# Attention rounds of four key tiles of one head, score tiles on TensorE's row halves, PSUM banks shared by stage

### What does this kernel compute?

```python
def attn(e, attn_w, attn_b, out_w, out_b):
    qkv = (e @ attn_w.T + attn_b).reshape(b, n, 16, 192).transpose(0, 2, 1, 3)
    q, k, v = split(qkv, 3)
    scores = einsum('bhki,bhqi->bhkq', k, q) / 8
    scores = where(arange(n)[:, None] <= arange(n)[None, :], scores, -10000.0)
    probs = softmax(scores, axis=2)
    out = einsum('bhkq,bhkl->bhql', probs, v).transpose(0, 2, 1, 3).reshape(b, n, 1024)
    return out @ out_w.T + out_b

def ffn(x):
    s = einsum('btd,dm->btm', x, Win) + bin_          # m: 64
    h = relu(s[..., None] * W1 + b1)                  # 16 inner
    g = einsum('btmh,mh->btm', h, W2) + b2
    return einsum('btm,md->btd', g, Wout) + bout

x = x + attn(layernorm(x))
x = x + ffn(layernorm(x))
```

### What was edited?

- A round is one head and four key tiles. Even key tiles are on rows 0 to 63 and odd ones on rows 64 to 127. For this each head's queries must be in both halves (`s_qx`, two DMA copies per head pair), and the keys are written to a staging tile and copied into place (four DMA copies per head pair). All of these go into SyncE's queue: 6 x 8 x 16 = 768.
- The last round of a head is its diagonal block: its four tiles (512, 384, 256 and 128 columns) are packed in two slots, so its exponentials have 896 and 384 columns. Before, a diagonal pair of heads had exponentials of 1024, 768, 512 and 256.
- `psO` takes one bank. The freed one goes to `psS`: 6 banks, of which the last two are a third score slot in stages of group 3 (chains then have one bank), and chain banks 2 and 3 elsewhere.
- The first half of a stage's layer norm is a stage earlier; some chains and side tasks (`LXR`, `XB`, `V`, `QK` 3, statistics) change places.
- GpSimd waits for the first stage's transposes after loading the first `wqk` and the first `wv`, ahead of all other weights.
- `s_s` lies in a buffer of `s_xln`.

```diff
 def rounds_of(i):
     nkt = 4 * (i % NG + 1)
-    return [(i, u, k0, k0 == 0, k0 + 2 == nkt) for u in range(NP) for k0 in range(0, nkt, 2)]
+    return [(i, h, k0, k0 == 0, k0 + 4 == nkt) for h in range(NH) for k0 in range(0, nkt, 4)]
+def slot_place(diag, j):
+    if not diag:
+        return (0, 0, 512), (512, 0, 512)
+    return ((0, 0, 512), (512, 128, 384)) if j == 0 else ((256, 256, 256), (512, 384, 128))
...
-        after(first, ("LS", nx, 0, 0), ("LS", nx, 0, 1), ("LR", nx, 0, 0))
...
+            after(lead + 5, ("LX", nx + 1, 0, 0), ("LX", nx + 1, 1, 0))
+            first_half(nx + 1, len(C) - 6)
...
+SLOTS = (2, 2, 2, 3)
...
-            while spent < pace * acted - PART * MM_US / 2:
+            while spent < pace * acted - PART * MM_US / 2 and not stop:
...
+                stop = SLOTS[i % NG] == 3 and not at
...
-        psS = st.enter_context(nc.psum_tensor("psS", [128, 2048], F32))
-        psO = st.enter_context(nc.psum_tensor("psO", [128, 1024], F32))
-        psF = [st.enter_context(nc.psum_tensor(f"psF{i}", [128, 512], F32)) for i in range(2)]
+        psS = st.enter_context(nc.psum_tensor("psS", [128, 3072], F32))
+        psO = st.enter_context(nc.psum_tensor("psO", [128, 512], F32))
+        psF0 = st.enter_context(nc.psum_tensor("psF", [128, 512], F32))
+        psF = [psF0[:, :], psS[:, 2048:2560], psS[:, 2560:3072]]
...
+            if s.kind == "S":
+                third = SLOTS[s.i % NG] == 3
+                for j in range(2):
+                    ring = [k for k in range(3) if k < 2 or (third and not open_ & {1, 2})]
+                    k = min(ring, key=lambda r: slot_used[r])
...
-                    f = 0 if ended[0] <= ended[1] else 1
+                    f = min([b for b in range(1 if third else 3) if b not in open_], key=lambda b: ended[b])
...
+                elif s.kind == "QK" and s.c1 == 8:
+                    out_of_psum(w, s[:4])
+                    if s.b:
...
+                        for hd in range(2):
+                            for par in range(2):
+                                e.dma_start(dst[64 * par:64 * par + 64, :, hd, :],
+                                            src[64 * hd:64 * hd + 64, :, par, :]).then_inc(k_in[u % 2], 16)
+                    else:
+                        c = slice(u * QB, (u + 1) * QB)
+                        e.dma_start(s_qx[0:64, c], s_q[64:128, c]).then_inc(q_in[u % 2], 16)
+                        e.dma_start(s_qx[64:128, c], s_q[0:64, c]).then_inc(q_in[u % 2], 16)
...
-                        if a:
-                            w.wait_ge(expd, 2 * a - 1 + j)
-                        for hi in range(2):
-                            lo, o = 64 * hi, j * 1024 + hi * 512
-                            mm = e.matmul(psS[:, o + c0:o + 512],
-                                          s_k[lo:lo + 64, u * T + kt * 128:u * T + (kt + 1) * 128],
-                                          s_q[lo:lo + 64, u * QB + c0:(u + 1) * QB],
+                    w.wait_ge(q_in[u % 2], 32 * (4 * i + u // 2 + 1))
+                    w.wait_ge(k_in[u % 2], 64 * (4 * i + u // 2 + 1))
+                    for j in range(2):
+                        if after_exp[a, j]:
+                            w.wait_ge(expd, after_exp[a, j])
...
+                        ko = u * T + (k0 + 2 * j + hd) * 128
+                        for half in range(2):
+                            col, q0, nq = slot_place(diag, j)[half]
+                            lo = 64 * half
+                            o = slot[a, j] * 1024 + col
+                            q = s_q if half == hd else s_qx
+                            mm = e.matmul(psS[:, o:o + nq], s_k[lo:lo + 64, ko:ko + 128],
+                                          q[lo:lo + 64, u * QB + q0:u * QB + q0 + nq],
                                           start=True, stop=True, skip_group_check=True)
...
+                    if unit >= 2:
                         w.wait_ge(ct_in[unit % 2], 16 * (unit // 2))
...
             wqk(0)
             wv(0)
+            for k in range(2):
+                w.wait_ge(xt_in[k], 32)
             for u in range(1, 4):
                 wqk(u)
```

More of the change, by code:

```diff
@@ L61, in tokens @@
         lead = len(C)
-        for r in range(2):
-            chain("BR", 0, r, 0)
     elif i < nst:
@@ L80, in tokens @@
                 chain("QK", nx, u, k)
+    if has_n:
+        for t in range(2):
+            chain("V", nx, t, 0)
     sc = len(C)
@@ L84, in tokens @@
     if has_n:
-        for t in range(4):
+        for t in range(2, 4):
             chain("V", nx, t, 0)
+        for k in range(2):
+            chain("QK", nx, 3, k)
     if has_e:
@@ L92, in tokens @@
     if has_n:
-        for u in range(3, 7):
+        for u in range(4, 7):
             for k in range(2):
                 chain("QK", nx, u, k)
-    if has_n:
-        first = lead - (6 if has_e else 10)
-        mid = lead + 2
-        after(first, ("LS", nx, 0, 0), ("LS", nx, 0, 1), ("LR", nx, 0, 0))
[L101 to L106, removed]
+    if i == 0:
+        for r in range(2):
+            chain("BR", 0, r, 0)
@@ new lines, in first_half @@
+    def first_half(st, at):
+        after(at, ("LS", st, 0, 0), ("LS", st, 0, 1))
+        after(at + 2, ("LR", st, 0, 0))
+        after(at + 3, ("LN", st, 0, 0), ("LX", st, 2, 0))
+        after(at + 4, ("LN", st, 0, 1), ("LX", st, 3, 0))
+    if has_n:
+        if i == 0:
+            first_half(nx, lead - 12)
+        p = 1 if has_e else lead - 6
+        after(p, ("LS", nx, 0, 2))
+        after(p + 1, ("LS", nx, 0, 3))
+        after(p + 3, ("LR", nx, 0, 1))
+        after(lead - 1, ("T1", nx, 0, 0), ("T1", nx, 1, 0))
+        for t in (2, 3):
+            after(lead + 2 if has_e else lead - 1, ("LN", nx, 0, t), ("T1", nx, t, 0))
@@ L107, in tokens @@
         if nx + 1 < nst:
-            after(lead + 6, ("LX", nx + 1, 0, 0), ("LX", nx + 1, 1, 0))
+            after(lead + 5, ("LX", nx + 1, 0, 0), ("LX", nx + 1, 1, 0))
+            first_half(nx + 1, len(C) - 6)
     if has_e:
         for t in range(4):
-            after(max(lead - 5, 0) + t, ("XB", epi, t, 0))
+            after((1, 2, lead, lead + 1)[t] if has_n else 0, ("LXR", epi, t, 0))
+            for h in range(2):
+                after(max(lead - 1, 0) + 2 * t + h if has_n else 0, ("XB", epi, t, h))
@@ L112, in tokens @@
             after(op0 + 2 * t + 1, ("LS", epi, 1, t))
[L113 to L116, removed]
+        after(op0 + 5, ("LR", epi, 1, 0))
+        after(op0 + 6, ("LN", epi, 1, 0), ("T2", epi, 0, 0), ("LN", epi, 1, 1), ("T2", epi, 1, 0))
+        after(min(op0 + 9, sc - 1), ("LR", epi, 1, 1))
@@ L117, in tokens @@
+        after(min(op0 + 10, sc - 1), ("LN", epi, 1, 2), ("T2", epi, 2, 0), ("LN", epi, 1, 3), ("T2", epi, 3, 0))
         for j in range(8):
@@ L123 @@
 MM_US = 0.216
+SLOTS = (2, 2, 2, 3)
+EVEN = (1, 1, 0.5, 0.5)
 def round_us(r):
-    cols = [512 - 128 * max(0, kt - 4 * (r[0] % NG)) for kt in (r[2], r[2] + 1)]
-    return 0.256 + sum(cols) / 2400, sum(cols) / 128 * 0.058, 0.50 + sum(cols) / 600
+    even = EVEN[r[0] % NG]
+    if r[4]:
+        return 0.576, 10 * 0.029, 1.20 + even * 0.642
+    return 0.688, 16 * 0.029, 1.842
 def plan(nst):
@@ L201, in plan @@
                 nxt = flat[n + 1]
-                while any(c[:4] == ("QK", nxt[0], nxt[1], 1) for c in C[nc_:]):
+                while any(c[:4] == ("QK", nxt[0], nxt[1] // 2, 1) for c in C[nc_:]):
                     take_part()
                 add("S", nxt[0], n + 1)
-            while any(c[:4] == ("V", i, 3, r[1] // 4) for c in C[nc_:]):
+            while any(c[:4] == ("V", i, 3, r[1] // 8) for c in C[nc_:]):
                 take_part()
-            short = False
-            while spent < pace * acted - PART * MM_US / 2:
+            short = stop = False
+            while spent < pace * acted - PART * MM_US / 2 and not stop:
                 if not short and not at and take_short():
@@ L212, in plan @@
                     break
+                stop = SLOTS[i % NG] == 3 and not at
             add("A", i, n)
-            if r[4]:
-                add("CT", i, r[1])
+            if r[4] and r[1] % 2:
+                add("CT", i, r[1] // 2)
             n += 1
@@ L275, in build_program @@
         s_q = sb("s_q", [128, NP * QB], BF16)
+        s_qx = sb("s_qx", [128, NP * QB], BF16)
+        s_kst = [sb(f"s_kst{k}", [128, QB], BF16) for k in range(2)]
         s_xlnT = sb("s_xlnT", [128, 8 * QB], BF16)
@@ L295, in build_program @@
         s_rs = [sb(f"s_rs{i}", [128, 4], F32) for i in range(2)]
[L296 to L300 removed]
+        s_rc = [sb(f"s_rc{k}", [128, 4], F32) for k in range(2)]
+        psS = st.enter_context(nc.psum_tensor("psS", [128, 3072], F32))
+        psO = st.enter_context(nc.psum_tensor("psO", [128, 512], F32))
+        psF0 = st.enter_context(nc.psum_tensor("psF", [128, 512], F32))
+        psF = [psF0[:, :], psS[:, 2048:2560], psS[:, 2560:3072]]
         ones = s_xr[0][:, 512:1024].bitcast(BF16)
@@ L304, in build_program @@
```

(78 more changed lines are left out.)

80 lines of the change are left out of this document (38 added, 42 removed).

### What did one profiled run look like?

The page is one execution under the profiler, slowest core; times in us unless marked ns, Lnnn a source line. Parts: engine busy times, 40 slices in busy tenths (PEclk is TensorE's granted clock), DMA queues, the critical chain, the costliest instruction groups (busy, mean ns, idle before and its releaser), DMA issues.

```text
span 2069.5 us, 43662 instructions; the slowest of 8 cores (2057.2 to 2069.5 us)
## 1 busy us (share of the span) xinstructions
PE 1691.1 (82%) x15494; PEld 853.9 (41%) x15762; DVE 774.2 (37%) x1638; ACT 1299.8 (63%) x1729; POOL 495.6 (24%) x661
## 2 busy tenths in 40 slices
PE   0589888888888888888888888888898988888855
PEld 0234444444433444444443444444443444444421
DVE  1243325343263424334263523434245342531224
ACT  0126767778735576767845577767864576678851
POOL 1123231121142313131142323122123323113111
PEclk9999999999999999999999999999999999999977
DMA  9523233132153414132042513223134333211113
GB/s 178 80 60 97 60 113 70 50 85 55 48 135 90 95 52 120 40 95 65 23 115 67 151 42 103 60 90 80 17 107 79 123 62 113 50 49 50 22 41 117
DMA packets 237537, 162.81 MB, mean 79 GB/s; under 512 B 211151, under 2 KB 211151, under 8 KB 236816
## 3 DMA queue, kind: packets, MB, share of 16 engines
q1 hardware_dynamic: 232448, 151.04, 28.3%
q0 software_dynamic: 4080, 8.92, 2.7%
q10 hardware_dynamic: 800, 0.05, 0.0%
HBM read 85.00 MB, written 33.55 MB: 57 GB/s over the span
## 4 chain that ended last, share of the span: by engine, by line
PE 59%; issue 12%; ACT 12%; DVE 9%; DMA 3%; POOL 2%; another core or an unknown queue 1%; SPq 0%; DVEq 0%; ACTq 0%; POOLq 0%
PE psF L431 37%; PE psS L455 12%; PE psO L483 10%; ACT s_probs L663 8%; DVE s_st L601 4%; ACT s_ct L676 2%; DMA s_xlnT<-s_xln 2%; POOL s_probs L720 1%; DVE s_xln L613 1%; PE psF L523 1%; DVE s_xr L627 1%; DVE s_combn L590 1%; ACT s_k L550 1%; DMA s_xr<-x 1%
## 5 line engine op out<-in xcount | busy, mean ns | idle before, releaser
L663 ACT ACTIVATE s_probs<-psS 128x1024 bf16<-128x1024 f32 (+3 forms) x1280 | 1072.2, 895 | 443.9 <-PE psS L455 438.4
L720 POOL TENSOR_TENSOR s_probs<-s_probs,s_tril 128x256 bf16<-128x256 bf16 x512 | 342.5, 683 | 1439.0 <-ACT s_probs L663 1434.2
L431 PE MATMUL psF<-s_xlnT,s_wqk 128*128 128x512 bf16 x1916 | 481.7, 384 | 147.1 <-DMA s_xlnT<-s_xln 77.9
L455 PE MATMUL psS<-s_q,s_k 64*128 64x512 bf16 (+3 forms) x2560 | 390.1, 357 | 111.5 <-ACT s_probs L663 103.7
L483 PEld LDWEIGHTS psO<-s_v,s_probs 128*128 128x128 bf16 x8704 | 356.5, 98 | 177.1 <-issue 45.2
L483 PE MATMUL psO<-s_v,s_probs 128*128 128x65 bf16 x8704 | 381.2, 195 | 12.6 <-POOL s_probs L720 9.7
L431 PEld LDWEIGHTS psF<-s_xlnT,s_wqk 128*128 128x128 bf16 x2048 | 175.7, 98 | 402.3 <-issue 241.6
L627 DVE TENSOR_TENSOR s_xr<-psF,s_xr 128x512 f32<-128x512 f32 x256 | 175.3, 688 | 305.5 <-PE psF L431 193.0
L431 PE MATMUL psF<-s_ow,s_ct 128*128 128x512 bf16 x963 | 250.3, 395 | 30.0 <-DVE s_xr L627 17.2
L431 PE MATMUL psF<-s_wv,s_xlnT 128*128 128x512 bf16 x961 | 245.3, 389 | 11.7 <-issue 7.3
L455 PEld LDWEIGHTS psS<-s_q,s_k 64*128 64x128 bf16 x2560 | 107.1, 94 | 202.6 <-issue 167.3
(11 more groups left out here) (38 smaller groups left out, 598.4 us busy)
## 6 DMA issues: line engine op xcount, KB each, us to landing
s_xr<-x SPq DMA_DIRECT2D x66, 512.0 KB, 6.1
out<-s_xr SPq DMA_DIRECT2D x64, 512.0 KB, 2.7
s_xl<-x SPq DMA_DIRECT2D x62, 512.0 KB, 5.5
s_wqk<-wqk_p POOLq DMA_DIRECT2D x8, 512.0 KB, 32.4
s_wv<-wv_r POOLq DMA_DIRECT2D x2, 1024.0 KB, 27.1
s_ow<-ow_r POOLq DMA_DIRECT2D x2, 1024.0 KB, 53.1
s_ct<-s_combn SPq DMA_TRANSPOSE x128, 2.4
s_xlnT<-s_xln SPq DMA_TRANSPOSE x64, 3.3
```

The costliest lines, as they stand in the source:

```text
L431: mm = e.matmul(psF[f][0:rows, :], lhs(c), rhs(c), start=c == 0, stop=c == 7, skip_group_check=True)
L455: mm = e.matmul(psS[:, o + c0:o + 512], s_k[lo:lo + 64, u * T + kt * 128:u * T + (kt + 1) * 128], s_q[lo:lo + 64, u * QB + c0:(u + 1) * QB ...
L663: e.activation(pv[:, :, c0:512], sv[:, :, c0:512], AF.Exp, bias=0.0, scale=0.125).then_inc(expd, 1)
L720: e.tensor_tensor(dg, dg, tri, ALU.mult).then_inc(masked, 1)
```

### How fast was the old version?

| | |
|---|---|
| time, median of 3 | 2073.73 us (2069.04 to 2170.91) |
| profiled execution: time, span | 2071.3 us, 2069.5 us |
| spans of the 8 cores | 2057.2 to 2069.5 us |
| TensorE (PE), matmul | 1691.1 us, 82% |
| ScalarE (ACT) | 1299.8 us, 63% |
| VectorE (DVE) | 774.2 us, 37% |
| GpSimd (POOL) | 495.6 us, 24% |
| granted TensorE clock, 8 cores | 0.963 to 0.968 |

### What did the forecast say?

The prediction took TensorE, busy 82% of the span, to bound the kernel. Its terms, 10 + 5 - 45 - 25 - 7 - 25 = -87 us, gave 1987 us, range 1925 to 2060.

### Did it help?

The kernel now needs 6.7% less time.

The changed kernel takes 1934.01 us (median of 4, 1932.01 to 2027.15) against 2073.28 us: a ratio of 0.9331, 95% interval 0.9309 to 0.9354. That is 139 us less, and inside the range given; 87 us had been forecast. The profiled execution took 1935.25 us with a span of 1933.7 us; the highest of the four times is an execution in which one die had a lower clock, and the ratio leaves it out.

What follows compares the result with a forecast made beforehand.

Steps and rivals of the forecast that it cites:

- TensorE sets the time and only its idle time counts: Whole kernel: TensorE, busy 82% of the span, sets the time; its matrix work stays almost the same, so its idle time counts.
- the wider diagonal pairs: Diagonal scores: halves of a pair differ in width, 1.27 us against 1.19 us, adding 10 us over 128 head pairs.
- Normalizing earlier is worth 7 us, by a transpose wait: Layer norm: normalizing earlier can take most of TensorE's second transpose wait, 7 us.
- The third slot is worth 45 us in group 3: Group 3 scores: a third slot uncouples score matmuls from exponentials, behind which they idle 104 us in all; 45 us credited.
- A third chain bank removes a third of the chains' waits, 25 us: Groups 0 to 2: query-key and output chains idle 53 and 21 us; a third bank should remove a third, 25 us.
- Later weights are worth 25 us: Start: most loads held back, so the 34.6 us transpose goes fast, but later chains wait for weights; 25 us credited.
- The copies cost 5 us in the first stage: First stage: query and key copies cost 5 us, as chains are used at once; later copies are made well ahead.
- The way to slower, copies that queue behind transposes: SyncE queue: 768 copies behind transposes, half of 128 head pairs wait 2.4 us; 154 us more, 2141 us; chance of slower 0.10.

### Why was the prediction right in its direction, and short by 52 us?

The kernel went from 2073.28 to 1934.01 us, ratio 0.9331. Two causes carry it, each measured by itself. The first is where the layer norm work stands in the engines' queues: this alone (with the loads and transposes that belong to it), put into the kernel before, gives 2004.13 us (ratio 0.9696). The second is the PSUM bank that rounds of one head set free: without it the changed kernel takes 1998.91 us (0.9645). In the order in which the runs peel it, the 139 us are, by differences of ratios: new order of steps 60 us (the kernel before with it takes 2012.68 us), rounds with their copies and the later weights 13, third chain bank 52 (1948.05 us with it and without the slot), third score slot 13. By the intervals of the ratios each of these is good to 5 or 6 us.

- *TensorE sets the time and only its idle time counts.* Right in the main: on the cores whose profile has every matmul, idle time fell by some 108 us. But busy time fell too, by some 32 us, where the prediction had 10 us more for the wider diagonal pairs; what shortened it stays open. The scores of rounds with a diagonal tile are busy 132.7 us against 129.9 before, 3 us more (136 us where the changed kernel has only two score slots).
- *Normalizing earlier is worth 7 us, by a transpose wait.* This is the step that failed. The wait it named did not shrink: it is 15.3 us in the changed kernel against 6.8 before, and 6.1 with the layer norm work moved alone. Reading the layer norm's move by this one wait missed what the norm does to two in-order queues, where the move is worth 63 us by the ratio. In the kernel before, ScalarE's two small activations for the inverse deviation stand right behind VectorE's statistics. ScalarE waits there 193 us in 56 times, and exponentials that are ready stand behind it; TensorE waits for these. The timeline of the kernel before has it in one place:

```profile
1288.14 0.61 PE L455 MATMUL psS<-s_q,s_k 64*128 64x512 bf16 x4
...
1291.11 0.29 ACT L670 ACTIVATE s_rs<-s_mv,s_eps 128x2 f32<-128x2 f32 x1 [3.08 <-DVE s_mv L605]
...
1291.63 1.94 ACT L663 ACTIVATE s_probs<-psS 128x1024 bf16<-128x1024 f32 x2
...
1292.80 0.39 PE L455 MATMUL psS<-s_q,s_k 64*128 64x512 bf16 x2 [2.16 <-ACT s_probs L663]
```

  The scores of the next round were there at 1288.75 us. ScalarE sat 3.08 us for the statistics, only then ran their exponentials, and TensorE's next scores came after 2.16 us of idle time. With the new order (2012.68 us) but these activations put back behind the statistics, the gain was gone (2081.66 us, ratio 1.0026). With the activations alone moved later (and what hangs on them) the wait went over to VectorE, whose statistics then stood in one block in front of the softmax normalization: 64 us of TensorE's time against 2.7, and 2062.42 us. Only both together, activations later and statistics spread, gave 2004 us; normalizing, its transposes and the loads of x moved with them, and what each of these adds wasn't tried. The page before had shown it, in a row of its costliest groups (busy us, mean ns | idle us before, and what ended it) that the prediction passed over:

```profile
L670 ACT ACTIVATE s_rs<-s_mv,s_eps 128x2 f32<-128x2 f32 x64 | 19.0, 297 | 192.6 <-DVE s_mv L605 192.6
```

  The prediction priced the late exponentials by the score slots alone and did not ask what held ScalarE.

  The Trainium skill, "PSUM — Partial Sum Buffer", section "Engine vs sequencer instructions", states that the queues of ScalarE, VectorE and GpSimdE are strictly first in, first out. The traces agree: in the new order ScalarE idles 209 us ahead of these activations with them right behind the statistics, and 58 us with them later.
- *The third slot is worth 45 us in group 3.* Right in its mechanism, and 37 us as measured in the three stages of group 3 and the last stage (152.3 to 143.1 us a stage and 146.3 to 137.3), where TensorE's waits for exponentials fall from 57 to 8 us. What was not seen is its price: the stages of group 3 leave one chain bank, and the assignment stays that way after the last scores. In the tail, what follows the last stage, eight output chains then go through one bank, most of them with a wait of 0.94 us for VectorE, and with the other bank back the tail is 55.7 instead of 75.3 us. Some of these chains ran 3.57 us instead of 1.89, so part of the 20 us is TensorE's clock, which was granted at 0.66 over the tail and at 0.73 with three banks. Net, the slot is worth 13 us. The 104 us of waits for exponentials that the 45 were taken from lay half in groups 1 and 2, and the layer norm's places made most of them: 46 us are left when only these are moved.
- *A third chain bank removes a third of the chains' waits, 25 us.* Right in direction, half in size: 52 us. The share was wrong: the third bank removes nearly all of the chains' waits for evacuation, from 59 us with two banks in the changed kernel to 7 with three. In group 1 alone it is 6.2 us a stage (104.9 to 98.7).
- *Later weights are worth 25 us.* The transposes did go fast (3.6 us against 34.6 on the chain), and TensorE began at 31 us. But the first stage is as long as before, 178.5 against 177.9 us. GpSimd issues the weights and then does the first masks, and it was held in its issuing until 83.6 us, so the first value products waited 14.3 us for the mask:

```profile
81.09 0.88 POOL L766 DMA_DIRECT2D s_fmat<-fmat  x1 [27.37 <-issue]
...
83.59 2.54 POOL L783 TENSOR_TENSOR s_probs<-s_probs,s_tril 128x256 bf16<-128x256 bf16 x4
```

  Loading all at once in the changed kernel makes the first stage 13 us longer, so the move is worth 13 us, and pays for what the rest of the change costs there. The hold does not come of the later loading: with all weights at once the changed kernel is held 31.3 and 27.7 us ahead of the same two loads, while the kernel before issues all its loads by 11.5 us without one. The change also halves the DMA scratch space (`dynamic_dma_scratch_size`, 4096 to 2048 bytes), which the diff above leaves out. This is the likely reason, but it wasn't put back alone.
- *The copies cost 5 us in the first stage.* Likely too low: that stage is 13.9 us longer than in the kernel before when both load all weights at once. The wait for copied keys is 4.3 us there, and the two transpose waits are longer by 5.8 and 8.1 us, the second with the copies ahead of these transposes in SyncE's queue (with the new order alone it is longer by 2.3). In the changed kernel the wait for copied keys is 16.2 us: a copy of keys landed up to 20.0 us after its issue, against 1.9 in the median. What of the 13.9 us is due to the copies alone wasn't tried.
- *The way to slower, copies that queue behind transposes.* It did not come: a wait of TensorE for copies shows once in the whole trace, in the first stage.
- *The rounds themselves* are a small matter. The changed kernel with the bank split of before is 13 us faster than the new order alone by the ratios, as much as the later weights, which it also has, are worth; group 2 gains 7.3 us a stage and group 1 loses 3.3. Which of even diagonals and single heads does either wasn't tried. On this evidence their worth is the bank that they set free.

### What carries over to other kernels?

Before costing a wait on the bounding engine, read the idle time of the engine that releases it: if that engine sits in front of a small instruction that waits for a third engine, moving that instruction later in its queue can be worth more than another buffer (here 66 us by the ratios: the kernel before with the new order takes 2012.68 us, and 2081.66 us with the two activations back behind the statistics). Spread the producer's work too, or the wait only changes engines. When buffers change their use by stage, look at what the last stage leaves for the tail.

### What did the runs show of the hardware?

Copying 32 or 64 KB between partitions by DMA holds SyncE for about 0.6 us each at issue (`s_k` copies: four in 2.57 us; `s_qx`: 0.55 and 0.60 us). At six copies a head pair this is near 3.7 us, and in the first stage they stand ahead of the next stage's transposes in its queue:

```profile
121.25 0.55 SPq L477 DMA_DIRECT2D s_qx<-s_q  x1
121.85 0.60 SPq L478 DMA_DIRECT2D s_qx<-s_q  x1
122.54 2.57 SPq L473 DMA_DIRECT2D s_k<-s_kst  x4
```

GpSimd sat 15.9 and 27.4 us in front of its thirteenth and fourteenth load issue with nothing in the profile to wait for, and 31.3 and 27.7 us in front of the same two with all weights loaded at once. The kernel before, which has 4096 bytes of DMA scratch space against 2048, issued the same seventeen loads in one go by 11.5 us. The scratch space wasn't changed by itself, so that it sets how many of these loads can be under way is not shown.
